# Key loads of the next batch moved on three queues of a two-layer attention kernel

## The chip, the cores and the metric

The kernel runs on one core of a Trainium2 chip (trn2). The metric is the device time of one execution in microseconds (us); kernels are compared by the median of their runs. Engines are named as in the profile: PE (TensorE), DVE (VectorE), ACT (ScalarE), POOL (GpSimd), SP (SyncE, which here only issues transfers).

## The reference, cut to what matters

Two pre-norm layers over x of shape 32 x 512 x 256, float32. Only layer 0 is touched:

```python
x = x + attn0(layernorm(x))      # 16 heads of 16, one key head and one value head for all (multi-query)
x = x + ffn0(layernorm(x))       # fp8-rounded 256x256 matmul, bf16 result, bias
x = x + attn1(layernorm(x))      # 16 heads, causal, ALiBi
x = x + ffn1(layernorm(x))

def attn0(x):                    # x: B x 512 x 256, dk = 16
    q = (x @ w_q.T).reshape(B, S, 16, dk)
    k = x @ w_k.T                # B x 512 x 16
    v = x @ w_v.T                # B x 512 x 16
    scores = einsum('bshd,btd->bhst', q, k) * softmax_scale
    return einsum('bhst,btd->bshd', softmax(scores), v).reshape(B, S, 256) @ w_out.T
```

## The kernel before

`layer_mqa` is layer 0, `layer` (not touched) is layer 1, which runs after it. Both take one batch element (512 positions, 4 tiles of 128) per body, over 32 batches, in software pipelining: a body b has work of batches b-2 to b+2 in it, and `par` is the parity that picks the buffer. The loop over bodies is written out in full, from -2 to 33.

In a body of layer 0 the scores of 16 heads x 4 tiles are computed twice: once row-wise for the row maximum (`max_tile`, PE line L435, reduced by DVE at L666), once transposed for the exponential (`exp_tile`, PE L449, ACT L564). One of each is a "pair", 64 pairs in a body. q and k are split into two float32r parts each, and the products of parts stand as rows in `q_op` and `k_op` (three terms, 16 rows each). `q_op` and `k_op` are two units: partitions 0 to 49 hold heads 0 to 7, partitions 64 to 113 heads 8 to 15. Rows 48 and 49 of a unit (and 112, 113) take the negative maxima, so that the matmul of `exp_tile` subtracts them.

The order on PE, ACT and DVE is one list, `PLAN_MQA`, 21 lines to a body; this text calls its lines steps 0 to 20. A `P` is a pair, a `V` one tile of probabilities times values (`pv_tile`, L468), and `kind:k:d` is task `kind` number k of batch b+d. Pairs are numbered by heads: pairs 0 to 31 compute exponentials of heads 0 to 7 of batch b and maxima of heads 8 to 15 of batch b; pairs 32 to 63 exponentials of heads 8 to 15 of batch b and maxima of heads 0 to 7 of batch b+1. So pair 32 (the third pair of step 10) is the first that needs unit 0 of batch b+1, and pair 0 of the next body the first that needs its unit 1 (`op_loaded[unit]`, waited for by PE).

Tasks that matter here: `qk:0`, `qk:1` project heads 0 to 7 and 8 to 15 of q (L504), `kv` projects k and v together (L509, copied by ACT to `kvf`, L621), `v` transposes v out of `kvf` (step 12), `m:k` transposes the split maxima of four heads (copied by ACT to `mrows`), `otr` transposes an output of `pv`, `split:k` is DVE's split of maxima (L679, L681), `exponent` is DVE's part of the fp8 rounding (L711). Task results and exponentials share four PSUM banks, maxima have three of their own (`BANKS_MQA`): PE may start a maximum only when DVE has reduced the one three before it.

POOL's body: split q unit 0 (`split_qk`), split k (`split_kv`, L795 and L797 writing `kparts`), `normalise(1, b-2)` and `over_s_in(b-2)` for the fp8 matmul (L778 to L828), `to_fp8(b-2)` (five large instructions from L837; waits for `exponent`), split q unit 1, `normalise(0, b+2)`, `finish_ffn`.

SP's body issues transfers in order, each behind its waits; they all use one queue. q parts go to DRAM and come back with heads on partitions (`store_parts`, L362; `load_queries`, L389, three loads of 256 KB to a unit); k parts are copied inside SBUF (`load_keys`, L375, three loads of 32 KB to a unit, both units at once); maxima rows are copied inside SBUF (`load_maxima`, L351, two of 8 KB for each four heads). `exp_tile` waits for these maxima at pairs 0, 16, 32 and 48.

Of the kernel before, what the change touches and what calls it, by code (L numbers as in the profile page):

```python
# [5 lines left out]
F32 = mybir.dt.float32  # L6
# [10 lines left out]
HEADS = 16  # L17
DH = 16
# [10 lines left out]
K_TERMS = [0, 1, 0]  # L29
HALF = HEADS // 2  # L30
HALF_ROWS = P // 2
# [40 lines left out]
PLAN_MQA = """  # L72
PPP   qk:0:1 stat2:2:-2 stat2:3:-2
PPP V m:1:0 otr:2:-1
PPP V ont:0:-1 kv:0:1
PPP V
PPP V
PPP   split:2:0 stat1:0:2
PPP V m:2:0 otr:3:-1
PPP V  # L80
PPP V ont:1:-1 exponent:0:-2
# [46 lines left out]
def layer_mqa(nc, x_in, x_out, w, consts):  # L128
# [5 lines left out]
    NT = S // P  # L134
# [26 lines left out]
    def valid(c):  # L161
        return not isinstance(c, int) or 0 <= c < NB

    def due(value):

        return not isinstance(value, int) or value > 0
# [15 lines left out]
    with ExitStack() as ctx:  # L182
# [27 lines left out]
        k_op = sb("k_op", [P, 2, S], F32R)  # L210
# [12 lines left out]
        kparts = sb("kparts", [2 * DH, 2, 2, S], F32R)  # L223
# [31 lines left out]
        kv_split = sem("kv_split")  # L255
        qk_stored = [sem("qk_stored_0"), sem("qk_stored_1")]
        op_loaded = [sem("op_loaded_0"), sem("op_loaded_1")]
# [59 lines left out]
        @block.sync  # L317
        def _(sp):
            places = {
                "ident": ident[:, :], "identb": identb[:, :],  # L320
                "w_qk": w_qk[:, :, :], "w_v": w_v[:, :, :], "w_o": w_o[:, :, :], "bias": bias[:, :],
                "kern": kern[:, :, :], "scale": scales[:, 0:1], "s_in": scales[:, 1:2], "s_k": scales[:, 2:3],
            }
            for name, ap in consts.items():
                sp.dma_start(places[name], ap).then_inc(consts_in, 16)

            def load_x(c, par):
                if not valid(c):
                    return

                if due(seen := (c - 2) * per["xt"] + 2):
                    sp.wait_ge(ps_full["xt"], seen)
                sp.dma_start(xin[:, par, :, :], x_tiles[c]).then_inc(x_loaded[par], 16)

            def load_residual(c):
                if not valid(c):
                    return

                if due(seen := 2 * c):
                    sp.wait_ge(ps_out["out"], seen)  # L340
                sp.dma_start(xres[:, :, :], x_tiles[c]).then_inc(xres_loaded, 16)

            def load_maxima(c, par, quad):
                if not valid(c):
                    return
                n = c * NQUAD + quad
                sp.wait_ge(ps_out["m"], n + 1)
                rows = HALF_ROWS * (quad // 2) + KA
                first = QUAD * (quad % 2)
                for r in range(M_ROWS):  # L350
                    sp.dma_start(q_op[rows + r:rows + r + 1, par, first:first + QUAD, :].bitcast(F32),  # L351
                                 mrows[r * QUAD:(r + 1) * QUAD, quad % 2, :].bitcast(F32)).then_inc(m_loaded, 16)

            def store_parts(c, par, k):
                if not valid(c):
                    return

                for unit in range(2):
                    if due(seen := 16 * UNIT_LOADS * (c - 1)):
                        sp.wait_ge(op_loaded[unit], seen)  # L360
                sp.wait_ge(qk_split, c * NQK + k + 1)
                sp.dma_start(qk_dram[par, :, k, :, :].rearrange("a p s -> p a s"),  # L362
                             qparts[:, k % 2, :, :].bitcast(F32)).then_inc(qk_stored[k % 2], 16)

            def load_keys(c, par):

                if not valid(c):
                    return
                sp.wait_ge(kv_split, c + 1)
                if due(seen := (c - 1) * HEADS * NT):  # L370
                    sp.wait_ge(ps_full["exp"], seen)
                for unit in range(2):
                    for g in range(len(K_TERMS)):
                        at = HALF_ROWS * unit + g * DH
                        sp.dma_start(k_op[at:at + DH, par, :].bitcast(F32),  # L375
                                     kparts[0:DH, par, K_TERMS[g], :].bitcast(F32)).then_inc(op_loaded[unit], 16)

            def load_queries(c, par, unit):

                if not valid(c):  # L380
                    return

                sp.wait_ge(qk_stored[unit], 16 * (c + 1))
                if due(seen := (c - 1) * HEADS * NT):
                    sp.wait_ge(ps_full["exp"], seen)
                for g in range(len(Q_TERMS)):
                    at = HALF_ROWS * unit + g * DH
                    src = qk_dram[par, Q_TERMS[g], unit, :, :]
                    sp.dma_start(q_op[at:at + DH, par, :, :].bitcast(F32),  # L389
                                 src.rearrange("(h d) s -> d h s", d=DH)).then_inc(op_loaded[unit], 16)  # L390

            def store_out(c, par):
                if not valid(c):
                    return
                sp.wait_ge(o_ready, 2 * c + 2)
                sp.dma_start(out_tiles[c], xo[:, par, :, :]).then_inc(stored[par], 16)

            def body(b, par):
                load_x(b + 2, par)
                load_maxima(b, par, 1)  # L400
                load_residual(b - 1)
                store_parts(b + 1, 1 - par, 0)
                load_keys(b + 1, 1 - par)
                load_queries(b + 1, 1 - par, 0)
                load_maxima(b, par, 2)
                load_maxima(b, par, 3)
                store_parts(b + 1, 1 - par, 1)
                load_queries(b + 1, 1 - par, 1)
                load_maxima(b + 1, 1 - par, 0)
                store_out(b - 2, par)  # L410

            over_bodies(sp, body)
            for par in range(2):
                sp.wait_ge(stored[par], 8 * NB)
# [346 lines left out]
        def _(pool):  # L761
# [49 lines left out]
            def split_kv(c, cp):  # L811
                if not valid(c):
                    return
                if due(seen := c):
                    pool.wait_ge(kv_split, seen)
                for unit in range(2):
                    if due(seen := 16 * UNIT_LOADS * (c - 1)):
                        pool.wait_ge(op_loaded[unit], seen)
                pool.wait_ge(ps_out["kv"], c + 1)
                split(kvf[:, cp, :], kparts[:, cp, :, :], kv_step, c).then_inc(kv_split, 1)  # L820

            def over_s_in(c):

                if not valid(c):
                    return
                pool.wait_ge(xn_ready[1], NT * (c + 1))
                settled()
                pool.tensor_scalar(z8[:, :, :], xn2[:, :, :], inverse[:, 0:1], 1.0,  # L828
                                   ALU.mult, ALU.mult).then_inc(z_ready, 1)

            def to_fp8(c):

                if not valid(c):
                    return
                pool.wait_ge(magic_ready, c + 1)
                settled()
                pool.tensor_scalar(magic8[:, :, :], magic8[:, :, :], FP8_MIN_NORMAL, FP8_MAGIC,  # L837
                                   ALU.max, ALU.mult).then_inc(fp8_step, 1)
                pool.wait_ge(fp8_step, 4 * c + 1)
                if due(seen := c):  # L840
                    pool.wait_ge(ps_full["ft"], seen)
                pool.tensor_tensor(z8[:, :, :], z8[:, :, :], magic8[:, :, :], ALU.add).then_inc(fp8_step, 1)
                pool.wait_ge(fp8_step, 4 * c + 2)
                pool.tensor_tensor(xq[:, :, :], z8[:, :, :], magic8[:, :, :], ALU.subtract).then_inc(fp8_step, 1)
                pool.wait_ge(fp8_step, 4 * c + 3)
                settled()
                pool.tensor_scalar(xn2[:, :, :], xq[:, :, :], FP8_OVERFLOW, 0.0,
                                   ALU.mult, ALU.mult).then_inc(fp8_step, 1)
                pool.wait_ge(fp8_step, 4 * c + 4)
                pool.tensor_tensor(xq[:, :, :], xq[:, :, :], xn2[:, :, :], ALU.add).then_inc(ffn_in, 1)  # L850
# [13 lines left out]

            def body(b, par):
                split_qk(b + 1, 0)
                split_kv(b + 1, 1 - par)
                normalise(1, b - 2, par)
                over_s_in(b - 2)
                to_fp8(b - 2)  # L870
                split_qk(b + 1, 1)
                normalise(0, b + 2, par)
                finish_ffn(b - 2, par, 0)
                finish_ffn(b - 2, par, 1)
# [1036 lines left out]
```

## Time and profile before

| | |
|---|---|
| median of 3 runs | 3949.47 us (3943.33 to 3952.45) |
| the profiled execution, its own time | 3952.45 us |
| its span in the trace | 3950.7 us |
| mean granted clock of PE, share of full speed | 0.974 |
| busy: PE, DVE, ACT, POOL | 3707.9, 2976.2, 2507.5, 1724.6 us |

The profile is that of one execution. A timeline row gives start and duration in us, the engine, the line of the kernel and the instruction (out<-in by the program's names), and in brackets the idle time before it with what ended it. Consecutive instructions of one kind are merged (xN). "SPq" is the issuing of transfers on SP; the time from an issue to its landing is given apart. Layer 0 lies at about 60 to 1780 us in its steady state, layer 1 behind it.

### The profile page before, as it was taken

Reading aid. Unit: us, or ns where it says so; the run is one execution under the profiler, and the core shown is the slowest. Engines: PE = TensorE matmul, PEld = TensorE weight load, DVE = VectorE, ACT = ScalarE, POOL = GpSimd, SP = SyncE. Lnnn points to the kernel's source line nnn. Section 1 sums busy time; section 2 is a strip of 40 time slices with the busy share of each in tenths; the row PEclk is TensorE's granted clock in tenths of the full one; section 3 lists DMA queues with packets and bytes.
Section 4 is the critical chain, followed back from the end, with each engine's and each line's share of the span. In section 5 each row is a group of like instructions: output and inputs, shape, how many; then the busy total and the mean of one; then the engine's idle time right before and its main releaser. Section 6 shows DMA issues by size and latency. Waiting matters only on the chain. (4 is left out here: it accounts for less than half of the span.)

```text
span 3950.7 us, 76074 instructions
## 1 busy us (share of the span) xinstructions
PE 3707.9 (94%) x25352; PEld 1872.9 (47%) x25352; DVE 2976.2 (75%) x8436; ACT 2507.5 (63%) x5347; POOL 1724.6 (44%) x1956
## 2 busy tenths in 40 slices
PE   5999999999999999999369999999999999999998
PEld 2344444444444444444135555555555555555554
DVE  4898889888888988897147677677677677677664
ACT  2777777777777777777125555555555555555554
POOL 1255555545555555554434334334334334334331
PEclk7999999999999999999679999999999999999999
DMA  3333333343333333332266576575575575575570
GB/s 69 72 69 85 84 80 72 78 91 71 80 78 86 68 87 79 82 69 52 48 101 108 91 126 107 92 126 108 91 125 106 93 126 106 93 125 105 94 125 23
DMA packets 323077, 352.93 MB, mean 89 GB/s; under 512 B 28101, under 2 KB 277371, under 8 KB 322683
## 3 DMA queue, kind: packets, MB, share of 16 engines
q1 hardware_dynamic: 320641, 347.01, 46.3%
q8 instruction: 206, 3.38, 0.4%
q14 instruction: 182, 1.49, 0.2%
q10 hardware_dynamic: 2048, 1.05, 0.1%
HBM read 221.08 MB, written 117.44 MB: 86 GB/s over the span
## 5 line engine op out<-in xcount | busy, mean ns | idle before, releaser
L666 DVE TENSOR_REDUCE maxima<-ps_vector 128x1 f32<-128x512 f32 x2048 | 1277.2, 681 | 172.4 <-PE ps_vector L435 166.2
L1559 DVE CUSTOM_DVE_ANT_0 ps_max<-ps_max,mask 128x128 f32<-128x128 f32 (+3 forms) x2048 | 987.0, 508 | 529.8 <-PE ps_max L1258 510.7
L1416 ACT ACTIVATE probs<-ps_exp 128x512 f32<-128x512 f32 (+3 forms) x2048 | 823.0, 440 | 782.3 <-PE ps_exp L1277 713.6
L564 ACT ACTIVATE probs<-ps_scalar 128x512 f32<-128x512 f32 x2048 | 1076.7, 603 | 179.9 <-PE ps_scalar L449 175.1
L435 PE MATMUL ps_vector<-k_op,q_op 48*128 48x512 f32 x2048 | 751.3, 452 | 66.7 <-DVE maxima L666 34.5
L449 PE MATMUL ps_scalar<-q_op,k_op 50*128 50x512 f32 x2048 | 745.3, 448 | 1.7 <-ACT probs L564 0.4
L1258 PE MATMUL ps_max<-k_op,q_op 99*128 99x128 bf16 (+3 forms) x2048 | 619.1, 304 | 20.2 <-DMA k_op<-qk_parts 16.7
L1273 PE MATMUL ps_exp<-q_op,k_op 101*128 101x512 bf16 (+3 forms) x2048 | 614.2, 301 | 25.1 <-ACT probs L1416 17.1
L435 PEld LDWEIGHTS ps_vector<-k_op,q_op 48*128 48x128 f32 x2048 | 342.1, 186 | 506.4 <-DVE maxima L666 366.8
L468 PE MATMUL ps_pv<-probs,v_op 128*32 128x512 f32 x4096 | 551.1, 610 | 0.5 <-ACT oT L576 0.5
L1704 POOL TENSOR_SCALAR neg_mean<-meanvar 128x4 f32<-128x4 f32 x64 | 12.6, 197 | 1088.8 <-issue 783.1
L1277 PE MATMUL ps_exp<-identb,maskb 128*128 128x128 bf16 x2048 | 449.3, 219 | 0.0
L1258 PEld LDWEIGHTS ps_max<-k_op,q_op 99*128 99x128 bf16 x2048 | 199.3, 97 | 389.7 <-DVE maxima L1559 250.5
L1295 PE MATMUL ps_pv<-probs,v_op 128*32 128x512 f32 (+3 forms) x4096 | 381.6, 445 | 1.0 <-ACT oT L1427 0.9
L449 PEld LDWEIGHTS ps_scalar<-q_op,k_op 50*128 50x128 f32 x2048 | 339.0, 185 | 19.5 <-issue 9.6
L1559 DVE DVE_READ_ACCUMULATOR2_ANT maxima<- 128x1 f32 x2048 | 289.1, 141 | 0.4
L1273 PEld LDWEIGHTS ps_exp<-q_op,k_op 101*128 101x128 bf16 x2048 | 199.7, 98 | 169.5 <-ACT probs L1416 72.5
L1332 PE MATMUL ps_task<-xT,w_qk 128*128 128x512 f32 x512 | 251.4, 615 | 1.5 <-ACT xT L1486 0.8
L1277 PEld LDWEIGHTS ps_exp<-identb,maskb 128*128 128x128 bf16 x2048 | 201.2, 98 | 52.1
L837 POOL TENSOR_SCALAR magic<-magic 128x1024 f32<-128x1024 f32 x32 | 116.7, 3646 | 182.8 <-DVE magic L711 182.8
L468 PEld LDWEIGHTS ps_pv<-probs,v_op 128*32 128x32 f32 x4096 | 81.0, 108 | 152.9 <-issue 151.9
L1723 POOL TENSOR_TENSOR qr<-qf,qparts 128x512 f32<-128x512 f32 x128 | 148.4, 1160 | 10.7
(127 smaller groups left out, 5172.6 us busy)
## 6 DMA issues: line engine op xcount, KB each, us to landing
q_op<-qk_parts SPq DMA_DIRECT2D x192, 256.0 KB, 5.9
qk_parts<-qparts SPq DMA_DIRECT2D x128, 384.0 KB, 3.1
q_op<-qk_parts SPq DMA_DIRECT2D x384, 128.0 KB, 6.4
k_op<-qk_parts SPq DMA_DIRECT2D x384, 128.0 KB, 6.8
qk_parts<-qparts SPq DMA_DIRECT2D x64, 512.0 KB, 3.3
xin<-in_x SPq DMA_DIRECT2D x32, 512.0 KB, 4.9
xres<-in_x SPq DMA_DIRECT2D x32, 512.0 KB, 4.6
x_mid<-xo SPq DMA_DIRECT2D x32, 512.0 KB, 3.2
```

Source lines behind the costliest of these rows:

```text
L435: pe.matmul(ps_vector[:, bank_of("vector", "max", k, d, par), :], q_op[rows, cp, h % HALF, i * P:(i + 1) * P], k_op[rows, cp, :], start=Tr ...
L449: pe.matmul(ps_scalar[:, bank_of("scalar", "exp", p, 0, par), :], k_op[at:at + KB, par, T * P:(T + 1) * P], q_op[at:at + KB, par, s % HALF ...
L468: mm = pe.matmul(ps_pv[VW * j:VW * (j + 1), q0:q0 + nq], v_op[:, cp, T, 0, :], probs[:, quad % 2, at:at + nq], start=(T == 0), stop=(T == ...
L564: act.activation(probs[:, quad % 2, at:at + S], ps_scalar[:, bank_of("scalar", "exp", p, 0, par), :], ACT.Exp).then_inc(ps_out["exp"], 1)
L666: dve.tensor_reduce(at, ps_vector[:, bank_of("vector", "max", k, d, par), :], AX.X, ALU.max).then_inc(ps_out["max"], 1)
L1258: pe.matmul(ps_max[:, bank, 0:keys], q_op[0:KA, cp * HEADS + h, i * P:(i + 1) * P], k_op[0:KA, kh, 0:keys], start=True, stop=True).then_in ...
L1273: mm = pe.matmul(ps_exp[:, bank, 0:nq], k_op[0:KB, kh, T * P:(T + 1) * P], q_op[0:KB, par * HEADS + s, q0:q0 + nq], start=True, stop=not C ...
L1277: mm = pe.matmul(ps_exp[:, bank, 0:P], maskb[:, :], identb[:, :], start=False, stop=True)
L1295: mm = pe.matmul(ps_pv[VW * j:VW * (j + 1), q0:q0 + nq], v_op[:, cp, T, quad * QUAD + j if CAUSAL else 0, :], probs[:, quad % 2, at:at + n ...
L1332: mm = pe.matmul(ps[:, :], w_qk[:, kt, k * P:(k + 1) * P], xT[:, cp, kt, :], start=(kt == 0), stop=(kt == KT - 1))
L1416: act.activation(probs[:, quad % 2, at:at + nq], ps_exp[:, bank, 0:nq], ACT.Exp).then_inc(exp_done, 1)
L1559: ins = dve.tensor_tensor_reduce(row, row, mask[:, S - keys:S], 1.0, LOWEST, ALU.add, ALU.max, at)
```

## The change

Four edits, all in layer 0:

- In the plan, `kv:0:1` moves from the end of step 2 to step 5, between `split:2:0` and `stat1:0:2`. It moves so on PE and ACT.
- On POOL, `split_kv(b+1)` moves from before `normalise(1, b-2)` to behind `over_s_in(b-2)`.
- On SP, `load_keys` is gone. `load_operands(unit)` issues a unit's q loads and k loads in turn (q, k, q, k, q, k); that of unit 0 waits for `kv_split`. So the k loads of unit 1 are issued with the q loads of unit 1, later in the body.
- On SP, `store_parts(b+1, ., 1)` goes ahead of `load_maxima(b, ., 3)`.

```diff
--- before.py
+++ after.py
@@ -72,10 +72,10 @@
 PLAN_MQA = """
 PPP   qk:0:1 stat2:2:-2 stat2:3:-2
 PPP V m:1:0 otr:2:-1
-PPP V ont:0:-1 kv:0:1
+PPP V ont:0:-1
 PPP V
 PPP V
-PPP   split:2:0 stat1:0:2
+PPP   split:2:0 kv:0:1 stat1:0:2
 PPP V m:2:0 otr:3:-1
 PPP V
 PPP V ont:1:-1 exponent:0:-2
@@ -362,20 +362,7 @@
                 sp.dma_start(qk_dram[par, :, k, :, :].rearrange("a p s -> p a s"),
                              qparts[:, k % 2, :, :].bitcast(F32)).then_inc(qk_stored[k % 2], 16)
 
-            def load_keys(c, par):
-
-                if not valid(c):
-                    return
-                sp.wait_ge(kv_split, c + 1)
-                if due(seen := (c - 1) * HEADS * NT):
-                    sp.wait_ge(ps_full["exp"], seen)
-                for unit in range(2):
-                    for g in range(len(K_TERMS)):
-                        at = HALF_ROWS * unit + g * DH
-                        sp.dma_start(k_op[at:at + DH, par, :].bitcast(F32),
-                                     kparts[0:DH, par, K_TERMS[g], :].bitcast(F32)).then_inc(op_loaded[unit], 16)
-
-            def load_queries(c, par, unit):
+            def load_operands(c, par, unit):
 
                 if not valid(c):
                     return
@@ -383,11 +370,15 @@
                 sp.wait_ge(qk_stored[unit], 16 * (c + 1))
                 if due(seen := (c - 1) * HEADS * NT):
                     sp.wait_ge(ps_full["exp"], seen)
+                if unit == 0:
+                    sp.wait_ge(kv_split, c + 1)
                 for g in range(len(Q_TERMS)):
                     at = HALF_ROWS * unit + g * DH
                     src = qk_dram[par, Q_TERMS[g], unit, :, :]
                     sp.dma_start(q_op[at:at + DH, par, :, :].bitcast(F32),
                                  src.rearrange("(h d) s -> d h s", d=DH)).then_inc(op_loaded[unit], 16)
+                    sp.dma_start(k_op[at:at + DH, par, :].bitcast(F32),
+                                 kparts[0:DH, par, K_TERMS[g], :].bitcast(F32)).then_inc(op_loaded[unit], 16)
 
             def store_out(c, par):
                 if not valid(c):
@@ -400,12 +391,11 @@
                 load_maxima(b, par, 1)
                 load_residual(b - 1)
                 store_parts(b + 1, 1 - par, 0)
-                load_keys(b + 1, 1 - par)
-                load_queries(b + 1, 1 - par, 0)
+                load_operands(b + 1, 1 - par, 0)
                 load_maxima(b, par, 2)
+                store_parts(b + 1, 1 - par, 1)
                 load_maxima(b, par, 3)
-                store_parts(b + 1, 1 - par, 1)
-                load_queries(b + 1, 1 - par, 1)
+                load_operands(b + 1, 1 - par, 1)
                 load_maxima(b + 1, 1 - par, 0)
                 store_out(b - 2, par)
 
@@ -864,9 +854,9 @@
 
             def body(b, par):
                 split_qk(b + 1, 0)
-                split_kv(b + 1, 1 - par)
                 normalise(1, b - 2, par)
                 over_s_in(b - 2)
+                split_kv(b + 1, 1 - par)
                 to_fp8(b - 2)
                 split_qk(b + 1, 1)
                 normalise(0, b + 2, par)
```

## Rows read from the trace of the kernel before

**Rows 1.** Layer 0: us, busy PE, PEld, DVE, ACT, POOL; PEclk, DMA, GB/s.
```profile
60.00:1780.00 1720.00, 1659.70 (x10499) 725.59 (x10499) 1524.75 (x2981) 1313.17 (x2487) 867.54 (x873) 0.99 0.36 78
```

**Rows 2.** Groups of instructions by line, 60 to 1780 us.
```profile
L666 DVE TENSOR_REDUCE maxima<-ps_vector 128x1 f32<-128x512 f32 x1939 | 1209.3, 681 | 140.4 <-PE ps_vector L435 134.3
```

**Rows 3.** What SP waited for, 60 to 1780 us (total, times, longest).
```profile
SPq L375 <- POOL kparts L797: 137.6, 30, 5.1
```

**Rows 4.** Timeline of PE in one body: start, duration, instruction [idle before].
```profile
929.80 1.90 PE L509 MATMUL ps_scalar<-xT,w_v 128*32 128x512 f32 x4
931.63 0.50 PE L435 MATMUL ps_vector<-k_op,q_op 48*128 48x512 f32 x1
...
936.11 0.38 PE L435 MATMUL ps_vector<-k_op,q_op 48*128 48x512 f32 x1
...
936.82 0.50 PE L435 MATMUL ps_vector<-k_op,q_op 48*128 48x512 f32 x1 [0.32 <-DVE maxima L666]
...
947.74 0.47 PE L435 MATMUL ps_vector<-k_op,q_op 48*128 48x512 f32 x1
...
952.29 0.66 PE L492 MATMUL ps_scalar<-ident,oT 128*128 128x128 f32 x4
...
953.21 0.39 PE L435 MATMUL ps_vector<-k_op,q_op 48*128 48x512 f32 x1
...
953.68 0.50 PE L435 MATMUL ps_vector<-k_op,q_op 48*128 48x512 f32 x1
...
966.20 0.49 PE L435 MATMUL ps_vector<-k_op,q_op 48*128 48x512 f32 x1
```

**Rows 5.** Timeline of DVE in the same body.
```profile
932.17 5.79 DVE L666 TENSOR_REDUCE maxima<-ps_vector 128x1 f32<-128x512 f32 x9 [2.24 <-PE ps_vector L435]
...
949.60 2.23 DVE L681 SCALAR_TENSOR_TENSOR mparts<-maxima,mparts 128x16 bf16<-128x16 f32 x1
951.75 1.87 DVE L666 TENSOR_REDUCE maxima<-ps_vector 128x1 f32<-128x512 f32 x3
953.55 0.24 DVE L724 RECIPROCAL recip<-ps_scalar 128x16 f32<-128x16 f32 x1
```

**Rows 6.** Timeline of POOL in the same body.
```profile
933.37 1.28 POOL L797 TENSOR_TENSOR kparts<-kvf,kparts 32x512 fp32r<-32x512 f32 x1
...
938.72 1.12 POOL L828 TENSOR_SCALAR z<-xn,inverse 128x1024 f32<-128x1024 bf16 x1 [0.17 <-POOL xn L789]
...
949.39 2.41 POOL L842 TENSOR_TENSOR z<-z,magic 128x1024 f32<-128x1024 f32 x1
```

**Rows 7.** Timeline of the queue on SP in the same body.
```profile
934.67 3.72 SPq L375 DMA_DIRECT2D k_op<-kparts  x6
938.49 1.47 SPq L389 DMA_DIRECT2D q_op<-qk_parts  x3
940.41 13.84 SPq L351 DMA_DIRECT2D q_op<-mrows  x4
959.71 0.38 SPq L362 DMA_DIRECT2D qk_parts<-qparts  x1
```

**Rows 8.** Line L389, its second and third load of that body: issues, landing.
```profile
L389 SPq DMA_DIRECT2D q_op<-qk_parts x2: 430/430/431, 939.1 to 939.5; - x2
DMA to landing us min/median/max: 6.2/6.6/7.0
```

**Rows 9.** Line L389, all 180 loads from 60 to 1780 us: landing.
```profile
DMA to landing us min/median/max: 4.0/5.9/7.7
```

**Rows 10.** Busy time and DMA share around these loads (columns as in rows 1).
```profile
935.70:939.00 3.30, 2.79 (x20) 1.12 (x21) 3.14 (x8) 3.27 (x7) 2.95 (x6) 1.00 0.22 50
939.00:944.50 5.50, 5.41 (x44) 1.98 (x35) 5.47 (x11) 4.03 (x8) 0.84 (x1) 1.00 0.96 147
```

**Rows 11.** Line L362, the store of q parts issued at 959.7: landing.
```profile
DMA to landing us min/median/max: 3.1/3.1/3.1
```

**Rows 12.** Timeline of PE at the first wait for loaded operands.
```profile
45.11 0.79 PE L435 MATMUL ps_vector<-k_op,q_op 48*128 48x512 f32 x1 [14.50 <-DMA q_op<-qk_parts]
```

## The prediction

> **What bounds the kernel now.** I read the stretches first: only layer 0, some 1720 us in steady state, is touched, and there PE is busy for 1659.7 us, DVE for 1524.8 [rows 1]. The group of the maxima gives the length of a body: 1939 reductions in 1720 us at 64 to a body are 30.3 bodies, 56.8 us each [rows 2]. Neither engine is the bound for a whole body. The timelines show them taking turns: PE leads through the tasks, DVE through runs of pairs. Two places matter.
>
> The first is step 2. `kv` keeps PE for 1.83 us (929.80 to the next pair at 931.63) [rows 4]; DVE had emptied its three banks by 929.93 and stood idle for 2.24 us until 932.17. Then it reduced nine tiles, those of steps 3 to 5, without a pause [rows 5], and in step 6 PE had to wait for it (0.32 us at 936.82) [rows 4]. So time is lost at step 2 on DVE, and at steps 5 and 6 PE has time to spare: `kv` is moved from the one to the other.
>
> The second is step 10. Its third pair, at 947.74, is the first that reads the next batch's unit 0 [rows 4]. SP's queue shows how that unit gets there: k loads from 934.67, the instant after POOL's split of k (933.37 + 1.28 = 934.65), q loads from 938.49, the next maxima from 940.41 [rows 6, 7]. The third q load is issued at about 939.5 and lands 7.0 us later, at 946.5 [rows 8]. PE needed it at 947.74. The slack is 1.2 us, and nothing waits; over the layer q loads land in up to 7.7 us [rows 9], which would leave 0.5. This slack, which no waiting time shows, is what the change draws on.
>
> **The front: moving kv.** Without `kv` in step 2, step 3's first pair comes at 929.80, and DVE's run starts at 929.80 + 0.54 = 930.34 (0.54 from 931.63 against 932.17), 1.83 us earlier [rows 4, 5]. The last pair of step 5 goes from 936.11 to 934.28 [rows 4]. `kv` follows some 0.33 us on (an estimate, two pairs being 0.24 to 0.34 us apart), at 934.61, until 936.44; PE's next pair is then at 936.5. DVE meanwhile has its tiles until 937.96 - 1.83 = 936.1, then split 2 and one statistic, some 0.8 us: `kv` is hidden behind that, to within 0.1 us. PE's step 6 then has its pairs, `pv`, `m:2` and `otr:3` in front of DVE's next task, so that about 0.7 of the 1.83 us is given back there. I take 1.05 us as gained when step 10 comes; bounds are 0.5 (more given back) and 1.83 (nothing). Unhindered, pair 32 would come at 947.74 - 1.05 = 946.7.
>
> **POOL's and SP's order.** SP's first k load left 4.87 us behind the start of `kv` on PE (934.67 - 929.80), ACT's copy and POOL's split in between [rows 4, 7]. POOL is free: `normalise(1)` and `over_s_in` now follow split 0 at once and take 5.2 us (from the split's end at 934.65 to the end of the `z` instruction, 938.72 + 1.12 = 939.84 [rows 6]), so they end near 932.8, and their move costs nothing. The new first load is thus at 934.61 + 4.87 = 939.48. Before, the first q load was at 938.49, since six k loads of 0.62 us (3.72 in all) lay ahead of it [rows 7]. Now q goes first: the q loads start 0.99 us later, not five.
>
> Three k loads now lie among them. Their issue, 3 x 0.62 = 1.86 us, is spread behind transfers that already fill the DMA engines: between 939.0 and 944.5 their share is 0.96 [rows 10]. So the price is the engines' own time. Six k loads and little else in 935.7 to 939.0 give a share of 0.22, that is 0.73 us, 0.12 us for each; three are 0.36 us [rows 10]. The bounds: 0, if they fit gaps, and 1.2, if the third q load lands a fixed 7.0 us behind its issue, which two k issues move by 1.2 us. I take 0.36, as the share of 0.96 says the engines, not the queue, are short. The last landing is then 946.53 + 0.99 + 0.36 = 947.88. PE starts with the landing (at the first such wait, the landing of the third load and the matmul are both at 45.1 [rows 12]), so pair 32 starts at about 947.88, 0.14 us later than now, having waited 1.2 us. The maxima of quad 2, issued at 942.8 instead of 940.4, are behind all of these in the queue, as they were before [rows 7]; they add 0 to 0.2 us, of which 0.13 lie under the maximum's matmul. I take 0.
>
> That the loads' completions come in a chain has a rule beside it. The Trainium skill (DMA: Bandwidth & Descriptors, Queues, rings and completion order) says that an engine's increment of a semaphore lands only after every earlier write of that engine; the maxima and the third k load could then not be early, whatever their size. The trace agrees as far as it goes (landing times grow from 6.2 to 7.0 us along the queue [rows 8]); taken without it, the small loads would land after their usual 2 us and only the q loads would count, and the sum would be 0.1 us a body lower.
>
> **Behind pair 32.** What does 0.14 us cost? PE's steps 10 and 11 are `qk:1`, `m:3` and `otr:0` (952.29 to 952.95), but DVE takes `otr:0` only at 953.55, because split 3 stood for 2.23 us at 949.60 and its tiles came late [rows 4, 5]. The third pair of step 12, which could have been at 953.21 + 0.24 = 953.45 (0.24 is the least distance of two pairs), waited until 953.68 for a bank [rows 4]. So PE had 0.23 us to spare, and a pair 32 that is 0.14 late gains 0.14 - 0.23 = -0.09 us a body. Above that each us of lateness counts in full; below it each us gained counts in full too, until DVE's own chain holds at about 0.9 us: split 3 stands until POOL's `z` instruction ends (949.39 + 2.41 = 951.80; split 3 ended at 951.83 [rows 5, 6]). That instruction follows `exponent`, which moves by 1.05 us, so DVE is released at 950.8 instead of 951.8.
>
> This is a lock in the Trainium skill (SBUF — State Buffer, SBUF: two separate sides): a VectorE instruction with two SBUF inputs and a GpSimd instruction exclude each other for a whole instruction. The trace agrees to 0.03 us. Without it split 3 would take its shortest time and the cap of 0.9 would be the front's 1.05.
>
> **Store before maxima 3.** `store_parts(1)`, issued at 959.71 after `to_fp8` [rows 7], goes ahead of the last two maxima loads, which left at about 953. They now leave near 959, five to six us later, and SP issues nothing else in between. Pair 48, which needs them, is at 966.20 [rows 4]: even with the store in front (3.1 us to its landing [rows 11]) and 2 us more they land at 964. Cost nothing, slack 2 us; without it each us would count. The k loads of unit 1 are needed at pair 0 of the next body, some 8 us after their landing: nothing.
>
> **Sum.** 31 bodies x -0.09 us = -3 us. Landings scatter upward more than downward (up to 7.7 against this body's 7.0 [rows 9]); 0.1 us more on average puts it at 0. Start and end of the layer: nothing. Against the profiled execution's own 3952.45 us (span 3950.7) the sum is 3952; the median of the runs is 3949.47, 0.08% below it, so I forecast 3950 us. Less than 0.2% (8 us, 0.25 us a body) can hardly be told from no change.
>
> **Rivals.** *A, the gain is kept* (faster). The k loads fit in gaps, and the q loads land sooner since the six k loads (0.73 us of the engines, worked out above) no longer run into the first of them; 0.3 us is my estimate for that. Price: with 0 for the k loads and 0.3 off, pair 32 is 0.52 early, 0.75 us a body gained, 3949.5 - 23 = 3926; the cap of 0.9 gives 3921.5. For it: nothing is left in the queue ahead of the q loads. Against it: a share of 0.96. Chance 0.27.
>
> *B, the loads are late* (slower). The third q load goes with its issue: 1.2 instead of 0.36 makes pair 32 0.98 late, 0.75 us a body lost, 3949.5 + 23 = 3973. If the third k load, issued 0.5 us behind it, lands as much later, 3988. It decides from a landing 0.23 + 0.25 = 0.48 us behind pair 32's present start, that is 948.2. For it: landing is 4.0 to 7.7 us whatever the queue does [rows 9]. Chance 0.28.
>
> *C, maxima 3 are late* (slower). The store delays them past pair 48, which takes over 2 us more than reckoned; each us beyond is 31 us, 3980 at one. Chance 0.03.
>
> *D, the likeliest*: the loads land when they are needed now, a gain of 1.05 us in front turns into a wait of 1.2 us at pair 32, and the time stays. Chance 0.42 with its own range of 3942 to 3958.
>
> **Chances and range.** Faster by over 0.2%: A, 0.27. Slower: B and C, 0.31. Within: 0.42. The range reaches from A's 3926 to B's 3973 and, as the k loads' bound is open upward, to 3978.
>
> **What would show it.** In the trace after: the idle of 2.24 us before step 3's tiles on DVE is about 0.4; the first load of `q_op` is 4.9 us behind `kv`; L435 shows idle "<-DMA" for 1.2 us a body at pair 32, some 37 us in the layer, where there is none now; split 3 is shorter than 2.23 us (about 1.4). The waits of SP for `kparts` (137.6 us now [rows 3]) grow, since the split comes later. If the idle at pair 32 is absent, A holds; if over 1.5 us, B. A wait for DMA at pair 48 would be C. I am wrong in the front if step 6 comes less than 0.5 us earlier in the body than now.

## The result and the profile after

The changed kernel took 4018.43 us (median of 4 runs, 4015.58 to 4025.86) against 3947.12 us before (here the median of 4 runs); ratio 1.0178, 95% interval 1.0161 to 1.0196. It is slower by 71 us, where I had forecast no change and a range up to 3978.

The profiled execution has a span of 4025.4 us, 74.7 more than before, and all of it lies in layer 0. The same stretch as in [rows 1] of the changed kernel (us, busy us of PE, PEld, DVE, ACT, POOL, then granted clock, DMA share, GB/s):

```profile
60.00:1780.00 1720.00, 1618.44 (x10072) 711.87 (x10071) 1427.23 (x2852) 1264.82 (x2386) 827.48 (x834) 0.95 0.36 75
```

There are 1857 reductions of maxima in it where [rows 2] had 1939, so a body takes longer. And the granted clock is 0.95 instead of 0.99: not only work, the engine's speed has changed. Groups of instructions in this stretch, after:

```profile
L656 DVE TENSOR_REDUCE maxima<-ps_vector 128x1 f32<-128x512 f32 x1857 | 1163.0, 682 | 214.3 <-PE ps_vector L425 208.4
...
L425 PE MATMUL ps_vector<-k_op,q_op 48*128 48x512 f32 x1858 | 665.0, 451 | 91.3 <-DMA k_op<-kparts 62.6 <-DVE maxima L656 21.9
...
L494 PE MATMUL ps_scalar<-xT,w_qk 128*128 128x512 f32 x232 | 157.2, 814 | 1.1
```

And the last of them before, where its line is L504:

```profile
L504 PE MATMUL ps_scalar<-xT,w_qk 128*128 128x512 f32 x244 | 122.1, 623 | 1.1
```

The maxima now wait 62.6 us for k loads, nothing before; and the projections of q take 814 ns each where they took 623. PE's longest wait for a transfer in the changed kernel, 60 to 1800 us (total, times, longest):

```profile
PE ps_vector L425 <- DMA k_op<-kparts: 62.6, 29, 3.0
```
What SP waited for in the same stretch, to be held against [rows 3]:

```profile
SPq L374 <- POOL kparts L787: 274.4, 29, 10.0
```

One body of PE before, only the projections `qk:0`, `qk:1` and the next `qk:0`; pair 32 stands at 947.74 in [rows 4]:

```profile
922.75 1.96 PE L504 MATMUL ps_scalar<-xT,w_qk 128*128 128x512 f32 x4
...
948.26 1.98 PE L504 MATMUL ps_scalar<-xT,w_qk 128*128 128x512 f32 x4
...
980.16 1.98 PE L504 MATMUL ps_scalar<-xT,w_qk 128*128 128x512 f32 x4
```

One body of PE after: `qk:0`, `kv`, pair 31, pair 32 (maximum and exponential), `qk:1`, the first pair behind it, the next `qk:0`:

```profile
902.99 1.98 PE L494 MATMUL ps_scalar<-xT,w_qk 128*128 128x512 f32 x4
...
914.86 1.90 PE L499 MATMUL ps_scalar<-xT,w_v 128*32 128x512 f32 x4
...
926.28 0.39 PE L425 MATMUL ps_vector<-k_op,q_op 48*128 48x512 f32 x1
...
928.88 0.50 PE L425 MATMUL ps_vector<-k_op,q_op 48*128 48x512 f32 x1 [2.19 <-DMA k_op<-kparts]
929.24 0.79 PE L439 MATMUL ps_scalar<-q_op,k_op 50*128 50x512 f32 x1
929.96 3.32 PE L494 MATMUL ps_scalar<-xT,w_qk 128*128 128x512 f32 x4
933.20 0.50 PE L425 MATMUL ps_vector<-k_op,q_op 48*128 48x512 f32 x1
...
961.96 1.96 PE L494 MATMUL ps_scalar<-xT,w_qk 128*128 128x512 f32 x4
```

Pair 32 starts 25.89 us behind `qk:0`, against 24.99 before: 0.90 us late. Then `qk:1` takes 3.32 us instead of 1.98. The stretches of that place show why: idle (926.5 to 928.8), pair 32, `qk:1`, and what follows, with the granted clock behind the five busy times:

```profile
926.50:928.80 2.30, 0.18 (x2) 0.00 (x0) 1.27 (x2) 1.26 (x3) 2.22 (x2) 1.00 0.35 33
928.80:929.96 1.16, 1.08 (x3) 0.47 (x3) 0.55 (x1) 0.00 (x0) 1.16 (x1) 0.70 0.00 0
929.96:933.20 3.24, 3.24 (x5) 1.17 (x4) 0.87 (x3) 0.60 (x1) 3.04 (x2) 0.58 0.00 0
933.20:936.00 2.80, 2.80 (x25) 1.46 (x26) 1.90 (x4) 2.60 (x5) 2.68 (x2) 1.00 0.00 0
```

Behind the idle time the clock goes to its lower level, 1.2 GHz, for most of `qk:1`, and back to 2.4 GHz behind it. The queue on SP in the same body, to be held against [rows 7]:

```profile
919.77 0.33 SPq L378 DMA_DIRECT2D q_op<-qk_parts  x1
920.14 0.56 SPq L380 DMA_DIRECT2D k_op<-kparts  x1
...
921.97 0.57 SPq L378 DMA_DIRECT2D q_op<-qk_parts  x1
922.58 0.51 SPq L380 DMA_DIRECT2D k_op<-kparts  x1
...
938.54 0.38 SPq L362 DMA_DIRECT2D qk_parts<-qparts  x1
938.96 1.19 SPq L351 DMA_DIRECT2D q_op<-mrows  x2
```
DVE in the same body, to be held against [rows 5]:

```profile
910.59 5.79 DVE L656 TENSOR_REDUCE maxima<-ps_vector 128x1 f32<-128x512 f32 x9 [0.39 <-PE ps_vector L425]
...
924.59 3.17 DVE L656 TENSOR_REDUCE maxima<-ps_vector 128x1 f32<-128x512 f32 x5 [0.21 <-PE ps_vector L425]
929.41 0.69 DVE L656 TENSOR_REDUCE maxima<-ps_vector 128x1 f32<-128x512 f32 x1 [1.64 <-PE ps_vector L425]
930.02 0.64 DVE L669 TENSOR_SCALAR mparts<-maxima 128x16 bf16<-128x16 f32 x1
930.69 0.17 DVE L671 SCALAR_TENSOR_TENSOR mparts<-maxima,mparts 128x16 bf16<-128x16 f32 x1
...
933.74 1.89 DVE L656 TENSOR_REDUCE maxima<-ps_vector 128x1 f32<-128x512 f32 x3 [2.87 <-PE ps_vector L425]
```

DVE's idle time of 2.24 us is 0.39, as forecast, but it stands twice behind pair 32. The load issued last (the third k load, 922.58) has this landing (line L380, that one load), which makes 928.78; PE starts 0.10 us behind it:

```profile
DMA to landing us min/median/max: 6.2/6.2/6.2
```

Step 6 begins 13.71 us behind `qk:0` (916.70 - 902.99), against 14.07 before (936.82 - 922.75 [rows 4]), so 0.36 us earlier. I had named less than 0.5 as the sign that I am wrong in the front. But my own working had PE's next pair at 936.5, only 0.32 earlier, so the sign was set wrongly and not the working up to there:

```profile
916.70 0.49 PE L425 MATMUL ps_vector<-k_op,q_op 48*128 48x512 f32 x1
```

Two of the 30 bodies from 72 us on kept the clock up, though PE waited 2.10 and 2.03 us in them. One of them, its `qk:0` at 1498.52:

```profile
1524.30 0.49 PE L425 MATMUL ps_vector<-k_op,q_op 48*128 48x512 f32 x1 [2.10 <-DMA k_op<-kparts]
...
1524.90 1.98 PE L494 MATMUL ps_scalar<-xT,w_qk 128*128 128x512 f32 x4
...
1555.56 1.96 PE L494 MATMUL ps_scalar<-xT,w_qk 128*128 128x512 f32 x4
```

These two bodies are 57.0 us long in the mean, the other 28 are 59.5 us long.

The 0.9 us of lateness alone is 28 us in 31 bodies. The loss is 74 between the two profiled executions. So the theory to test is that the wait costs twice, by lateness and by the clock. The rivals: lateness and its echo on DVE are all; the moved store or POOL's order costs something; the gain in front is lost elsewhere anyway.

### The profile page after: what moved, and what is told of

Its sections match the earlier page's. It is cut to its first block and busy times, and to the rows that moved or that the text cites. A ratio compares the mean times of both kernels' runs of the same rounds, so it can differ in the third digit from the quotient of the medians.

```text
span 4025.4 us, 76045 instructions
## 1 busy us (share of the span) xinstructions
PE 3736.8 (93%) x25352; PEld 1890.3 (47%) x25352; DVE 2940.5 (73%) x8436; ACT 2513.7 (62%) x5347; POOL 1722.8 (43%) x1956
## 3 DMA queue, kind: packets, MB, share of 16 engines
q10 hardware_dynamic: 2048, 1.05, 0.1%
## 5 line engine op out<-in xcount | busy, mean ns | idle before, releaser
L425 PE MATMUL ps_vector<-k_op,q_op 48*128 48x512 f32 x2048 | 737.6, 453 | 112.1 <-DMA k_op<-kparts 79.4
L439 PE MATMUL ps_scalar<-q_op,k_op 50*128 50x512 f32 x2048 | 727.9, 449 | 1.6 <-ACT probs L554 0.4
L1694 POOL TENSOR_SCALAR neg_mean<-meanvar 128x4 f32<-128x4 f32 x64 | 12.6, 197 | 1088.4 <-issue 783.6
L768 POOL TENSOR_SCALAR neg_mean<-meanvar 128x4 f32<-128x4 f32 x64 | 12.5, 195 | 399.9 <-DVE meanvar L691 399.6
L494 PE MATMUL ps_scalar<-xT,w_qk 128*128 128x512 f32 x256 | 175.8, 824 | 2.9 <-ACT xT L611 1.8
```

Of the source, the lines that this page charges most:

```text
L425: pe.matmul(ps_vector[:, bank_of("vector", "max", k, d, par), :], q_op[rows, cp, h % HALF, i * P:(i + 1) * P], k_op[rows, cp, :], start=Tr ...
L439: pe.matmul(ps_scalar[:, bank_of("scalar", "exp", p, 0, par), :], k_op[at:at + KB, par, T * P:(T + 1) * P], q_op[at:at + KB, par, s % HALF ...
```

## The experiments

Worked out from the starts of `qk:0`, of pair 32 and of `qk:1` in each trace, in us, means over 27 bodies of the steady state (the last column is the ratio to the kernel before, run again beside each group of experiments with medians of 3947.6 to 3948.8, with its 95% interval):

| kernel | qk:0 to pair 32 | to qk:1 | to next qk:0 | body | qk:1 takes | time | ratio |
|---|---|---|---|---|---|---|---|
| before | 25.00 | 0.53 | 31.43 | 56.96 | 1.98 | 3947.1 | |
| changed | 25.81 | 0.80 | 32.74 | 59.36 | 3.39 | 4018.4 | 1.0178 (1.0161 to 1.0196) |
| e3, PE busy, 8 | 27.26 | 0.43 | 30.99 | 58.68 | 1.98 | 4002.6 | 1.0140 (1.0125 to 1.0155) |
| e7, PE busy, 4 | 25.88 | 0.60 | 30.99 | 57.47 | 1.98 | 3962.8 | 1.0034 (1.0021 to 1.0047) |
| e2, q loads ahead | 23.62 | 0.53 | 31.43 | 55.58 | 1.98 | 3903.7 | 0.9890 (0.9873 to 0.9906) |
| e1, queue only | 25.00 | 0.53 | 31.48 | 57.01 | 1.98 | 3948.8 | 1.0004 (0.9995 to 1.0013) |
| e4, kv in step 4 | 25.11 | 0.55 | 31.38 | 57.04 | 1.98 | 3949.3 | 1.0006 (0.9996 to 1.0015) |
| e5, q q q k k k | 25.68 | 0.76 | 32.51 | 58.95 | 3.27 | 4009.3 | 1.0154 (1.0137 to 1.0171) |
| e6, store back | 25.85 | 0.80 | 32.93 | 59.58 | 3.58 | 4023.9 | 1.0187 (1.0170 to 1.0204) |
| e8, old queue | 28.92 | 0.88 | 32.95 | 62.75 | 3.65 | 4131.1 | 1.0464 (1.0448 to 1.0479) |
| e9, one k load | 25.22 | 0.66 | 31.96 | 57.84 | 2.85 | 3978.3 | 1.0075 (1.0058 to 1.0092) |
| e10, q ahead, kv in step 2 | 24.98 | 0.53 | 31.44 | 56.95 | 1.98 | 3948.1 | 0.9999 (0.9989 to 1.0010) |

**Keeping PE busy in the wait (e3, e7).** The edit, with `range(8)` in e3 and `range(4)` in e7:

```diff
+                held = held_before("vector", "max", k, d, b, par)
+                if held:
+                    pe.wait_ge(*held)
                 if i == 0 and h % HALF == 0:
-
+                    if unit == 0 and held:
+                        for n in range(8):
+                            pe.matmul(ps_vector[:, bank_of("vector", "max", k, d, par), 0:D],
+                                      ident[:, :], w_o[:, n % KT, :], start=True, stop=True)
                     pe.wait_ge(op_loaded[unit], 16 * UNIT_LOADS * (c + 1))
-                if held := held_before("vector", "max", k, d, b, par):
-                    pe.wait_ge(*held)
```

> The changed kernel, and behind pair 31 PE computes eight 128x256 matmuls of constants (about 2.0 us) into the bank that pair 32's maximum then overwrites; the wait for the operands stands behind them. The output is not touched. Theory 1 (the wait of 2.2 us costs twice: pair 32 comes 0.9 us late, and PE's clock falls behind the idle time, so that qk:1 takes 3.4 us instead of 2.0): PE no longer idles, the granted clock stays at full, qk:1 takes 2.0 us, and the kernel is about 1.5 us a body quicker than the changed one, 3970 us (3960 to 3985), ratio to the kernel before 1.006. Theory 2 (the lateness of the operands and what follows from it is all): 4018 us as the changed kernel, or slower by what the extra matmuls are not hidden, ratio 1.018 or more.

It took 4002.6 us, 18 more than my bound. The clock came back (0.99 from 60 to 1780 us, `qk:1` at 1.98 us), but the eight matmuls took 3.7 us, not 2.0: each of these float32 matmuls shows as two instructions of PE, and these are the sixteen:

```profile
971.68 3.72 PE L425 MATMUL ps_vector<-w_o,ident 128*128 128x256 f32 x16
```

They made pair 32 another 1.45 us late. The part of the body behind it was 1.75 us shorter than in the changed kernel. The edit was too large for a verdict, hence e7.

> As the run with eight extra matmuls before pair 32, but with four of them. In that run the eight took 3.7 us of PE, 1.5 us more than the wait of 2.2 us they were to fill, and pair 32 came 27.26 us behind qk:0 instead of 25.81; behind pair 32 the body was 2.0 us shorter than in the changed kernel. Theory 1 (the clock): four take 1.8 us, pair 32 stays at 25.8 us, and the 2.0 us behind it stay gained: a body of 57.4 us, 3960 us (3952 to 3970), ratio 1.003. Theory 2 (lateness alone): the time behind pair 32 was shorter in that run since DVE had caught up in the longer pause; with four it is again that of the changed kernel, 4018 us.

It took 3962.8 us: theory 1 by its number. PE in one body, the four matmuls, pair 32 and `qk:1`:

```profile
954.79 1.99 PE L425 MATMUL ps_vector<-w_o,ident 128*128 128x256 f32 x8
957.40 0.49 PE L429 MATMUL ps_vector<-k_op,q_op 48*128 48x512 f32 x1 [0.61 <-DMA k_op<-kparts]
957.50 0.47 PE L443 MATMUL ps_scalar<-q_op,k_op 50*128 50x512 f32 x1
957.90 1.98 PE L498 MATMUL ps_scalar<-xT,w_qk 128*128 128x512 f32 x4
```

Its stretch from 60 to 1780 us, with the granted clock behind the five busy times:

```profile
60.00:1780.00 1720.00, 1670.84 (x10646) 759.76 (x10646) 1469.38 (x2944) 1305.45 (x2465) 856.98 (x862) 0.99 0.37 78
```

Pair 32 is as late as in the changed kernel (25.88 us behind `qk:0` against 25.81), the work is more by four useless matmuls a body, and the kernel is 56 us faster, since the engine did not stand still in front of `qk:1`. So of the 71 us about 56 are the clock's and 15 the lateness's. The rival, lateness with its echo, would have given 4018. The changed kernel's own trace bears the clock's part out without any useless work, by the two bodies of 57.0 us among those of 59.5. By that difference the clock would cost 28 x 2.5 us, the whole 71; but two bodies are few, and each stands right behind slow ones, so I keep e7's split and take it that the clock's share may be larger.

**q loads ahead of the k split (e2).**

```diff
-                if unit == 0:
-                    sp.wait_ge(kv_split, c + 1)
                 for g in range(len(Q_TERMS)):
                     ...
                     sp.dma_start(q_op[at:at + DH, par, :, :].bitcast(F32), ...)
+                if unit == 0:
+                    sp.wait_ge(kv_split, c + 1)
+                for g in range(len(K_TERMS)):
+                    at = HALF_ROWS * unit + g * DH
                     sp.dma_start(k_op[at:at + DH, par, :].bitcast(F32), ...)
```

> The changed kernel, but the q loads of unit 0 are issued as soon as the q parts are stored, and only the k loads behind them wait for the split of k. Theory 1 (the place where kv stands is good, and the loads' lateness alone spoils it): the last k load lands some 5 us before it does now, no wait of PE at pair 32, the front's gain (1.46 us a body in the trace of the changed kernel) is kept for the most part: 3910 us (3900 to 3925), ratio 0.991. Theory 3 (the gain in front is given back behind step 10 by DVE or ACT whatever the loads do): 3947 us, ratio 1.000. Theory 4 (the store ahead of maxima 3, or POOL's order, costs time): over 3955 us.

3903.7 us, 1.1% faster than the kernel before: theory 1. It keeps kv's place, POOL's order and the moved store, so none of these by itself costs what the change lost. In its groups of instructions, the idle time before the maxima (L427) names no DMA any more:

```profile
L427 PE MATMUL ps_vector<-k_op,q_op 48*128 48x512 f32 x1987 | 703.7, 445 | 33.0 <-DVE maxima L658 23.9
```
Its pair 32 on PE, 23.61 us behind `qk:0` at 902.83:

```profile
926.44 0.46 PE L427 MATMUL ps_vector<-k_op,q_op 48*128 48x512 f32 x1
```
DVE in the same body, at step 3 and at split 3:

```profile
910.41 5.79 DVE L658 TENSOR_REDUCE maxima<-ps_vector 128x1 f32<-128x512 f32 x9 [0.40 <-PE ps_vector L427]
...
928.11 2.38 DVE L671 TENSOR_SCALAR mparts<-maxima 128x16 bf16<-128x16 f32 x1
930.52 0.18 DVE L673 SCALAR_TENSOR_TENSOR mparts<-maxima,mparts 128x16 bf16<-128x16 f32 x1
```

The whole gain in front, 25.00 - 23.62 = 1.38 us a body, arrives at the body's end (56.96 - 55.58 = 1.38). 31 x 1.38 = 43 us; measured are 43.8 (3947.55 - 3903.72, against the runs of the kernel before beside this one).

**The queue alone (e1), and the queue of e2 with kv in step 2 (e10).** In both, the plan and POOL are those of the kernel before:

```diff
-PPP V ont:0:-1
+PPP V ont:0:-1 kv:0:1
 ...
-PPP   split:2:0 kv:0:1 stat1:0:2
+PPP   split:2:0 stat1:0:2
 ...
+                split_kv(b + 1, 1 - par)
                 normalise(1, b - 2, par)
                 over_s_in(b - 2)
-                split_kv(b + 1, 1 - par)
```

> The changed order on SP alone (q and k loads in turn, k loads of unit 1 later, the store ahead of maxima 3); kv is back in step 2 and POOL splits k ahead of normalise, as before. Theory 1: the first load leaves at the split's end, as the k loads did, so the unit is complete about 3 us earlier than before: no wait, 3947 us (3940 to 3955), ratio 1.000. Theory 4 (the order on SP costs by itself: the store ahead of maxima 3, or k loads of unit 1 later): at least 0.5 us a body, over 3963 us.

> The queue order of the fast variant (q loads as soon as they are stored, k loads behind the split of k), with kv back in step 2 and POOL's order of before. Theory 1 (the queue order gives nothing by itself; the gain of the fast variant, 1.38 us a body, is that of kv's place): 3947 us, ratio 1.000. Theory 8 (earlier q loads are worth something by themselves): 3935 us or less.

3948.8 and 3948.1 us, no change from 3947.1 either time. The order on SP by itself costs nothing and brings nothing, and neither do earlier q loads. The gain needs kv's new place, and so does the loss: with kv in step 2 all three queue orders (before, e1, e10) give 3947 to 3949 us.

**kv in step 4 (e4).**

```diff
-PPP V
-PPP   split:2:0 kv:0:1 stat1:0:2
+PPP V kv:0:1
+PPP   split:2:0 stat1:0:2
```

> The changed kernel with kv at the end of step 4 instead of in step 5; all else is as changed. kv then starts about 0.9 us earlier in the body, and the operands land 0.9 us earlier. Theory 1 with the clock as a step: the wait at pair 32 shrinks from 2.2 to about 1.3 us and the lateness against the kernel before from 0.9 to 0.0; if the clock stays up at this shorter wait, 3945 us (3935 to 3955); if it still falls, 3985 us (3975 to 3995). Theory 2 (lateness alone, us for us): 0.9 us a body less than the changed kernel, 3990 us.

3949.3 us, within my first branch, but not for its reason: there was no wait of 1.3 us, since the gain in front was gone. DVE's idle time had only moved, from step 3 to step 5. I put it down to `kv` standing behind a `pv` there, with no backlog of pairs on DVE to cover both; no run tests that reason by itself. DVE at step 5 in one body:

```profile
938.43 1.89 DVE L656 TENSOR_REDUCE maxima<-ps_vector 128x1 f32<-128x512 f32 x3 [1.82 <-PE ps_vector L425]
```
Pair 32 of that body on PE, 25.06 us behind `qk:0` at 925.26:

```profile
950.32 0.47 PE L425 MATMUL ps_vector<-k_op,q_op 48*128 48x512 f32 x1
```

Of the three places tried, only step 5, which has three pairs and no `pv` behind them, makes the gain. This run says nothing of the clock at shorter waits.

**The order of the six loads (e5) and their number (e9).** e5:

```diff
                 if unit == 0:
                     sp.wait_ge(kv_split, c + 1)
                 for g in range(len(Q_TERMS)):
                     ...
                     sp.dma_start(q_op[...], ...)
+                for g in range(len(K_TERMS)):
+                    at = HALF_ROWS * unit + g * DH
                     sp.dma_start(k_op[...], ...)
```

> The changed kernel with the loads of each unit in the order q, q, q, k, k, k, still behind the split of k. It asks what makes the six loads take 9.0 us from the first issue to the last landing, where I had reckoned 8.4. Theory 5 (the k loads between them delay the issue of the third q load, which lands a time behind its issue): the third q load is issued 1.2 us earlier and the last landing comes 0.5 us earlier or more; the wait at pair 32 falls to 1.7 us or less, 4000 us or less. Theory 6 (the engines' time for the bytes): the same 9.0 us and the same 4018 us (4010 to 4025).

4009.3 us, between the theories' numbers, nearer theory 6's. The third q load is issued 1.2 us earlier, and pair 32 comes only 0.13 us earlier (25.68). Counted from the first issue, its third q load lands at 7.9 us instead of 8.6, but the three k loads behind it then take 0.3 us each, and the last landing is at 8.86 instead of 8.99 (means over 27 bodies). So the order hardly matters, and the issue is not what holds the last landing, though it has a small part.

e9:

```diff
-    UNIT_LOADS = 2 * len(Q_TERMS)
+    UNIT_LOADS = (len(Q_TERMS) + 1, 2 * len(Q_TERMS))
 ...
+                    if unit == 1 or g == 0:
                         sp.dma_start(k_op[at:at + DH, par, :].bitcast(F32), ...)
```

> The changed kernel without two of the three k loads of unit 0 (terms 1 and 2 of heads 0 to 7 multiply stale values; the output is not the reference's; each engine's instructions are the same in number and size, SP issues two loads less). It measures what a k load costs among the q loads. Theory 6 (each takes the engines about 0.32 us there, as (9.0 - 8.04) / 3): the unit is complete 0.6 us sooner, at 8.4 us behind the first issue, the wait at pair 32 falls from 2.2 to 1.6 us, and the kernel to 3998 us or less (3990 to 4005); less still if the clock falls in fewer bodies. Theory 7 (0.12 us each, as I had reckoned from the queue before; the rest of the 9.0 us is not the k loads'): 8.8 us behind the first issue, and 4010 us or more.

Pair 32 comes 0.59 us earlier than in the changed kernel (25.22), 0.30 us for each load left out, theory 6's number; its two q loads behind each other are also issued sooner, which by e5 is worth little. In one body, PE's wait:

```profile
963.89 0.50 PE L426 MATMUL ps_vector<-k_op,q_op 48*128 48x512 f32 x1 [1.55 <-DMA q_op<-qk_parts]
```

The time, 3978.3 us, is 12 us under my bound: 40 us gained, of which 0.59 x 31 = 18 are the lateness. The rest is the clock: behind shorter waits (1.5 us in the mean) `qk:1` took longer than 2.0 us in 19 of 30 bodies, mean 2.85 us; in the changed kernel (2.1 us, 1.59 to 2.51 and once 3.03) in 28 of 30, mean 3.39. The 11 bodies of e9 with the clock up are 56.5 us long, the 19 others 58.6. The length of the wait alone does not decide it: the clock stayed up behind waits of up to 1.74 us and fell behind one of 1.11.

**The store (e6) and the old queue (e8).** e6 puts `store_parts(b + 1, 1 - par, 1)` behind `load_maxima(b, par, 3)` again; e8 takes SP's whole order from the kernel before and leaves plan and POOL changed:

```diff
                 load_maxima(b, par, 2)
-                store_parts(b + 1, 1 - par, 1)
                 load_maxima(b, par, 3)
+                store_parts(b + 1, 1 - par, 1)
```

and in e8:

```diff
-                load_operands(b + 1, 1 - par, 0)
+                load_keys(b + 1, 1 - par)
+                load_queries(b + 1, 1 - par, 0)
                 ...
-                load_operands(b + 1, 1 - par, 1)
+                load_queries(b + 1, 1 - par, 1)
```

> The changed kernel with the store of the second q parts behind maxima 3 again, as before. Theory 1: the maxima for pair 48 have slack either way, so 4018 us (4012 to 4024) as the changed kernel. Theory 4 (the store ahead of them costs a part of the loss): under 4010 us.

> The changed plan and POOL order, with SP's order of the kernel before: six k loads behind the split of k, then the q loads, and the store behind maxima 3. Theory 1: the first q load leaves 3.8 us later than in the changed kernel, the unit is complete 2.8 to 3.6 us later, the wait at pair 32 grows from 2.2 to about 5.3 us, and each us counts in full: 4018 + 31 x 3.2 = 4117 us (4095 to 4130). Theory 3 (the late operands are not what costs): within 10 us of 4018.

e6: 4023.9 us; its interval covers the changed kernel's ratio, so the moved store costs nothing that these runs can tell (some 7 us either way). e8: 4131.1 us, 1 us over the upper edge. The queue on SP in one body of it:

```profile
1029.53 3.72 SPq L375 DMA_DIRECT2D k_op<-kparts  x6
1033.35 1.47 SPq L389 DMA_DIRECT2D q_op<-qk_parts  x3
```
And pair 32 on PE there:

```profile
1041.46 0.79 PE L435 MATMUL ps_vector<-k_op,q_op 48*128 48x512 f32 x1 [4.92 <-DMA q_op<-qk_parts]
```

Pair 32 is 3.1 us later than in the changed kernel, and the body 3.4 us longer. `qk:1` is little slower than there (3.65 us against 3.39), though the wait is over twice as long: the clock's toll hardly grows with it, while the lateness counts almost us for us. It also shows that the change's new queue order was worth 113 us to it; with the old one, moving `kv` would have cost 4.6%.

## Why the prediction was wrong, step by step

- *Front: DVE's idle time at step 2.* Right: 0.39 us left of 2.24. The gain when step 10 comes was mis-sized: 1.38 us (e2), where I took 1.05 with the bounds 0.5 and 1.83. In e2 (medians over 27 bodies) PE is 1.84 us ahead at the end of step 5, 0.39 at step 6's first pair, which now stands behind `kv`, and 1.38 again by step 8: the pairs of step 6, 0.6 us apart before, are 0.34 and 0.24 apart. So 0.46 us were given back, where I took 0.7.
- *POOL and SP.* Right to 0.1 us: the first load 16.78 us behind `qk:0` (919.77 - 902.99), reckoned 939.48 - 922.75 = 16.73. POOL's order cost nothing in e2, beside the full gain of the front; no run puts it back alone.
- *The k loads among the q loads.* The first step that failed, by size: I took 0.12 us for each, from their share in a queue with little else; e9 gives 0.30 each. From first issue to last landing it is 9.01 us (919.77 to 928.78); I had 8.04 + 0.36 = 8.40. My way of taking the price, from a stretch in which the loads run alone, was the mistake; the bound of 1.2 held. By e5 and e9 the price is the same wherever the k loads stand among or behind the q loads; why a load costs more there than alone stays open.
- *PE starts with the landing.* 0.10 us behind it. Together: 0.05 + 0.61 + 0.10 = 0.76, so pair 32 was 0.90 us late in that body (0.81 in the mean), not 0.14.
- *A wait of 1.2 us, whose length is harmless.* The step that failed in kind. I priced pair 32 by when it comes and took the wait before it as free, since the time was gained in front. The wait was 2.1 us, and an idle PE was not the same as a busy one. The sum has no term for PE's clock, that is, it put it at nothing without a reason. The clock fell behind the wait in 28 of 30 bodies, and pair 32's exponential and `qk:1` ran at 1.2 GHz. By e7 this is 1.9 us a body, 56 of the 71 us. The trace of before has no such wait in layer 0's steady state (its clock there is 0.99 [rows 1]), but my own text named a wait of 1.2 us for each body and asked nothing of what PE would do behind it. The Trainium skill (TensorE: Matmul & The Clock Gate, HAM oscillation — how this bites in real kernels) describes this pattern, a wait for a DMA in each turn of a loop, behind which each turn starts at the low clock. The traces agree with the pattern: in the changed kernel the granted clock is 0.58 over `qk:1`, in e7 0.99 over the layer. The waits that the Trainium skill shows there are some 3 to 5 us long; here waits of 2.1 us in the mean were enough in 28 of 30 bodies, and the measurement decides.
- *What PE has to spare behind pair 32.* Mis-sized in my disfavour: with the clock up, the body behind pair 32's `qk:1` is 0.44 us shorter than before (31.43 - 30.99, e7), where I had 0.23. So lateness costs 0.88 + 0.07 - 0.44 = 0.51 us a body, which is e7's body against the one before.
- *The cap of 0.9 us by DVE's lock.* Wrong: e2 gained 1.38. Split 3 does stand until POOL's `z` instruction ends, but that instruction moves with the front's gain, which I had undersized. In the changed kernel split 3 is short (0.64 and 0.17 us, where I forecast 1.4), since DVE comes to it late.
- *Store ahead of maxima 3.* Right: free, as far as e6 can tell.
- *The range.* Its upper edge of 3978 left out B's own second price of 3988.

Of the rivals, B was nearest (late loads, slower), with 3973 to 3988; its lateness of 0.98 us is near the measured 0.90 of that body (0.81 in the mean), and its sign, a wait over 1.5 us, came true. But its mechanism did not: the third q load does not keep a fixed distance from its issue (it lands 6.3 us behind it here, 7.1 before, 7.05 in e5; means), and issuing it 1.2 us earlier in e5 brought pair 32 only 0.13 us. So B's lateness was near by luck, and it has no clock either. A, at 0.27, forecast that the gain is kept; e2 keeps it, with 1.38 us a body where A had 0.75, but by a queue that does not hold the q loads behind the split of k, and not since the k loads fit in gaps.

## What to carry to other kernels

Where a change moves slack from one place to another, price the wait that arises by what it does to PE's clock too, not only by when the work behind it comes; some 2 us of idle PE in each turn of a loop here cost nearly four times what the lateness did (56 against 15 us by e7). Filling the wait with useless matmuls, a cheap test, separates the two. And let a queue wait only for what the next transfer needs: the q loads, held behind a wait for the split of k, left too late for pair 32, and with that went all that the better place of `kv` had won.

## What the runs showed of the hardware

- Useless work paid: four float32 matmuls (1.99 us of PE) in the wait made the kernel 56 us faster than the same kernel without them (3962.8 against 4018.4).
- Behind waits of nearly the same length the clock can fall or stay: in the changed kernel it stayed up behind waits of 2.10 and 2.03 us and fell behind 28 others of 1.59 to 3.03; the two bodies were 57.0 us long, the others 59.5.
- A load of 32 KB inside SBUF took 0.12 us of the DMA engines in a nearly idle queue (an estimate, 0.22 x 3.3 us / 6 [rows 10]) and held the last landing back by 0.30 us among loads of 256 KB.
- In e2 it is the first instruction of split 3 that stands (L671, 2.38 us at 928.11), and it has one input; in the kernel before it was the second, with two (2.23 us [rows 5]). Both ended within 0.05 us of POOL's `z` instruction, which in e2 ran for 2.36 us from 928.08 on.
